# Four loads of x with a semaphore each, and the first batch of the context loaded a stage ahead

### What is the reference?

```python
x = x + L0_xattn(ctx, ctx, layernorm(x), mask_int, ...)      # 16 heads
x = x + L0_ffn(layernorm(x), ...)                            # 8 experts, top 2, 2 shared
x = x + L1_xattn(layernorm(x), ctx, ctx, mask_add, ...)      # 1 head
x = x + L1_ffn(layernorm(x), ...)
x = x + L2_xattn(layernorm(x), ctx, ctx, ..., lengths)       # 16 heads
x = x + L2_ffn(layernorm(x), ...)
x = x + L3_xattn(layernorm(x), ctx, ctx, ...)                # self-attention, then attention to ctx
x = x + L3_ffn(layernorm(x), ...)

def L0_xattn(values, keys, query, mask, Wv, Wk, Wq, Wo, bo):
    v, k, q = values @ Wv.T, keys @ Wk.T, query @ Wq.T       # split into 16 heads of 16
    energy = where(mask == 0, -1e20, einsum('nqhd,nkhd->nhqk', q, k))
    attn = softmax(energy / sqrt(16), axis=3)
    return einsum('nhqk,nkhd->nqhd', attn, v) @ Wo.T + bo
```

### What was edited?

The load of x is cut into four, each with a semaphore; the statistics of the first layer norm move from the block of constants into VectorE's program of L0a, where each four tiles wait for their piece. The block of constants waits for no load any more: TensorE waits for the weights and the context before its first projection, GpSimd for the rows of biases in `bias_parts`. The context's buffer 0 becomes resident (`ctx0`): it is loaded for L0a in the block of constants, and for L2a by the sync engine in L1f; L0a and L2a leave out that load. The order of issue at the start is x in four pieces, context, weights, rows of biases.

```diff
--- before.py
+++ after.py
@@ -176,15 +176,19 @@
 def constants(nc, k, dram):
 
     st = Stage(nc, "const")
-    built, link_v, loaded = st.sem("built"), st.sem("dve_step"), st.sem("loaded")
+    built, link_v = st.sem("built"), st.sem("dve_step")
+    k.x_loaded = [st.sem(f"x{q}_loaded") for q in range(4)]
+    k.weights_loaded, k.brow_loaded = st.sem("weights_loaded"), st.sem("brow_loaded")
     bits, mod8 = st.sb("row_i", [P, 1], I32), st.sb("row_mod_8", [P, 1], I32)
     with st.ctx, nc.Block() as block:
         @block.sync
         def _(sp):
-            sp.dma_start(k.x[:, :, :], dram["x"].rearrange("(t p) d -> p t d", p=P)).then_inc(loaded, 16)
-            sp.dma_start(k.attn_w[0][:, :, :], dram["attn_w"][:, AT_L0:AT_L0 + AW, :]).then_inc(loaded, 16)
-            sp.dma_start(k.attn_brow[:, :, :], dram["attn_brow"]).then_inc(loaded, 16)
-            sp.wait_ge(loaded, 3 * 16)
+            for q in range(4):
+                sp.dma_start(k.x[:, 4 * q:4 * q + 4, :], dram["x"].rearrange("(t p) d -> p t d", p=P)[:, 4 * q:4 * q + 4, :])\
+                  .then_inc(k.x_loaded[q], 16)
+            sp.dma_start(k.ctx0[:, :, :], dram["ctxT"][:, :, 0:S]).then_inc(k.weights_loaded, 16)
+            sp.dma_start(k.attn_w[0][:, :, :], dram["attn_w"][:, AT_L0:AT_L0 + AW, :]).then_inc(k.weights_loaded, 16)
+            sp.dma_start(k.attn_brow[:, :, :], dram["attn_brow"]).then_inc(k.brow_loaded, 16)
 
         @block.gpsimd
         def _(gp):
@@ -204,15 +208,12 @@
             link(nc.vector.tensor_scalar(mod8[:, :], bits[:, :], E - 1, None, ALU.bitwise_and))
             link(nc.vector.tensor_copy(k.row_expert[:, :], mod8[:, :]))
             link(nc.vector.tensor_copy(k.ident16[:, :], k.ident[:, :]))
-            v.wait_ge(loaded, 3 * 16)
-            for t in range(NT):
-                ins = nc.vector.bn_stats(k.stats[:, t, :], k.x[:, t, :])
-            link(ins)
 
 
 def bias_parts(nc, k, gp, st, stacked, in_q, in_k):
 
     link = Chain(gp, st.sem("bias_step"))
+    gp.wait_ge(k.brow_loaded, 16)
     parts = in_q[0:1, 0:NPART * 5, :].rearrange("o (n m) d -> o n m d", n=NPART)
     left = in_k[0:1, 0:2 * 5, :].rearrange("o h d -> o (h d)").bitcast(F32).rearrange("o (m d) -> o m d", m=5)
     link(nc.gpsimd.tensor_copy(parts[:, 0, :, :], k.attn_brow[:, :, :]))
@@ -364,6 +365,7 @@
     pair_mask, mask_row = jobs[0].mask == "pair", jobs[0].mask == "batch"
     cross = [b for b in range(n_jobs) if not jobs[b].kv_self]
     cross_no = {b: c for c, b in enumerate(cross)}
+    early = 0 if jobs[0].kv_self else 1
     if pair_mask:
         raw_loaded, mask_made = [sem(f"mask{i}_loaded") for i in range(2)], sem("mask_made")
 
@@ -373,7 +375,7 @@
     ROWS = 16 * BUF * (1 + mask_row)
 
     mv = st.sb("mv", [P, 4, NT])
-    ctxT = [st.sb(f"ctxT{i}", [P, KC, S]) for i in range(2)]
+    ctxT = [k.ctx0, st.sb("ctxT1", [P, KC, S])]
     xn = [st.sb(f"xn{i}", [P, QT, D]) for i in range(2)]
     xT = st.sb("xT", [P, KC, S])
     rest = [st.sb(f"rest{i}", [P, 2, S]) for i in range(2)]
@@ -446,6 +448,8 @@
         def _(sp):
             def load(b):
                 c, at = cross_no[b], jobs[b].at
+                if c < early:
+                    return
                 if c >= 2:
                     sp.wait_ge(v_ready, cross[c - 2] + 1)
                 sp.dma_start(ctxT[c % 2][:, :, :], dram["ctxT"][:, :, at * S:(at + 1) * S])\
@@ -597,8 +601,8 @@
 
             def project_k(b):
                 W, kv = jobs[b].W, kv_of(b)
-                if b in cross_no:
-                    pe.wait_ge(ctx_loaded[cross_no[b] % 2], 16 * (cross_no[b] // 2 + 1))
+                if b in cross_no and cross_no[b] >= early:
+                    pe.wait_ge(ctx_loaded[cross_no[b] % 2], 16 * (cross_no[b] // 2 + 1 - (early and not cross_no[b] % 2)))
                 for f in range(2):
                     for c in range(KC):
                         last = nc.tensor.matmul(pM2[0][:, f, :], W[:, WK * KC + c, f * P:(f + 1) * P], kv[:, c, :],
@@ -780,6 +784,8 @@
 
             if fused:
                 fuse_tensor(pe, pN[0], pN[1][:, 0, 0:KC])
+            if first_stage:
+                pe.wait_ge(k.weights_loaded, 32)
             if jobs[0].kv_self:
                 project_x(0)
                 project_q(0)
@@ -891,7 +897,14 @@
                     if i == 15 and b - 2 in out_no:
                         take_output(b - 2, 0)
 
-            layer_norm_scale(nc, k, v, Chain(v, ln_step), mv, sq_ready, sq_done)
+            link = Chain(v, ln_step)
+            if first_stage:
+                for t in range(NT):
+                    if t % 4 == 0:
+                        v.wait_ge(k.x_loaded[t // 4], 16)
+                    ins = nc.vector.bn_stats(k.stats[:, t, :], k.x[:, t, :])
+                link(ins)
+            layer_norm_scale(nc, k, v, link, mv, sq_ready, sq_done)
             normalise(0)
             normalise(1)
             if fused:
@@ -1510,6 +1523,8 @@
                   .then_inc(xn_stored, 16)
             for to, at, n in attn_next:
                 sp.dma_start(k.attn_w[to][:, 0:n, :], dram["attn_w"][:, at:at + n, :]).then_inc(attn_loaded, 16)
+            if L1:
+                sp.dma_start(k.ctx0[:, :, :], dram["ctxT"][:, :, 0:S]).then_inc(attn_loaded, 16)
             if not L2:
                 sp.wait_ge(experts_set, 1)
             if f.split:
@@ -1530,7 +1545,7 @@
                                  yk[c * T:(c + 1) * T, :].rearrange("(p t) d -> p t d", p=P)[:, 4 * q:4 * q + 4, :])\
                       .then_inc(back_loaded[q], 16)
             if attn_next:
-                sp.wait_ge(attn_loaded, 16 * len(attn_next))
+                sp.wait_ge(attn_loaded, 16 * (len(attn_next) + L1))
             if L3:
                 for q in range(4):
                     sp.wait_ge(combined, 8 * (q + 1))
@@ -2027,6 +2042,7 @@
         def sb(name, shape, dt=F32):
             return ctx.enter_context(nc.sbuf_tensor(name, shape, dt))
         self.x = sb("x_sb", [P, NT, D])
+        self.ctx0 = sb("ctx0_sb", [P, KC, S])
         self.attn_w = [sb(f"attn_w{i}_sb", [P, AW, D]) for i in range(2)]
         self.attn_bcol = sb("attn_bcol_sb", [P, 8 + KC])
         self.attn_brow = sb("attn_brow_sb", [1, 5, D])
```

### Where does the old version spend its time?

The page is one execution under the profiler, slowest core; times in us unless marked ns, Lnnn a source line. Parts: engine busy times, 40 slices in busy tenths (PEclk is TensorE's granted clock), DMA queues, the critical chain, the costliest instruction groups (busy, mean ns, idle before and its releaser), DMA issues. The chain is left out here.

```text
span 2502.5 us, 36537 instructions
## 1 busy us (share of the span) xinstructions
PE 2233.6 (89%) x13750; PEld 1759.3 (70%) x13750; DVE 959.0 (38%) x2244; ACT 762.2 (30%) x1729; POOL 496.9 (20%) x650
## 2 busy tenths in 40 slices
PE   4999889998889999996899599999976999998794
PEld 2565578996778899995565488899864666564673
DVE  5555252225433211105565422222224545565433
ACT  1444411221222232231456211111111454555121
POOL 3410001440000222211120112111201121120173
PEclk9999989998989999998899599999996999999697
DMA  7662204883121588765672411112115656761166
GB/s 153 103 85 34 73 22 138 269 277 116 42 95 50 177 270 271 261 232 118 80 87 28 183 49 67 68 68 106 67 69 63 78 73 75 90 73 44 62 192 199
DMA packets 128658, 288.17 MB, mean 115 GB/s; under 512 B 18945, under 2 KB 86789, under 8 KB 117734
## 3 DMA queue, kind: packets, MB, share of 16 engines
q1 hardware_dynamic: 113286, 248.74, 41.5%
q0 software_dynamic: 15200, 37.12, 4.6%
HBM read 207.28 MB, written 31.06 MB: 95 GB/s over the span
## 5 line engine op out<-in xcount | busy, mean ns | idle before, releaser
L1622 PE MATMUL L2f_pU<-L2f_tileT,L2f_weights 128*128 128x256 f32 (+1 forms) x1536 | 285.2, 347 | 2.6 <-DVE L2f_tileT L1707 2.6
L1622 PEld LDWEIGHTS L2f_pU<-L2f_tileT,L2f_weights 128*128 128x128 f32 x1536 | 254.9, 192 | 30.8 <-DVE L2f_tileT L1707 3.2
L847 DVE TENSOR_REDUCE L3a_negmax<-L3a_pN 128x2 f32<-128x512 f32 (+1 forms) x256 | 156.1, 621 | 157.1 <-PE L3a_pN L645 84.4
L1718 DVE TENSOR_TENSOR L2f_hidden<-L2f_gate,L2f_pU 128x256 f32<-128x256 f32 (+1 forms) x192 | 72.4, 377 | 328.7 <-ACT L2f_gate L1986 328.7
L1635 PE MATMUL L1f_pY<-L1f_weights,L1f_hidden 128*128 128x256 f32 x880 | 196.1, 379 | 0.0
L1991 ACT ACTIVATE L1f_hidden<-L1f_pU,L1f_weights 128x128 f32<-128x128 f32 (+1 forms) x304 | 109.5, 411 | 280.4 <-PE L1f_pU L1622 280.4
L1635 PEld LDWEIGHTS L1f_pY<-L1f_weights,L1f_hidden 128*128 128x128 f32 x880 | 164.9, 190 | 21.1
L959 ACT ACTIVATE L3a_probsT<-L3a_pT 128x512 f32<-128x512 f32 (+1 forms) x256 | 136.8, 547 | 84.9 <-PE L3a_pT L675 44.2
L1622 PE MATMUL L1f_pU<-L1f_tileT,L1f_weights 128*128 128x128 f32 (+1 forms) x960 | 142.1, 306 | 0.0
L1635 PE MATMUL L2f_pY<-L2f_weights,L2f_hidden 128*128 128x256 f32 x640 | 142.0, 379 | 0.0
L1986 ACT ACTIVATE L2f_gate<-L2f_pU 128x256 f32<-128x256 f32 (+1 forms) x192 | 66.8, 348 | 239.3 <-PE L2f_pU L1622 239.3
(11 more groups left out here) (671 smaller groups left out, 3989.0 us busy)
## 6 DMA issues: line engine op xcount, KB each, us to landing
L1f_weights<-in_L1f_w SPq DMA_DIRECT2D x32, 1028.0 KB, 6.9
L1f_weights<-in_L1f_w SPq DMA_DIRECT2D x32, 1024.0 KB, 7.3
L0f_weights<-in_L0f_w SPq DMA_DIRECT2D x33, 768.0 KB, 5.4
L2f_weights<-in_L2f_w SPq DMA_DIRECT2D x8, 2048.0 KB, 7.9
L0f_weights<-in_L0f_w SPq DMA_DIRECT2D x33, 384.0 KB, 4.9
L3a_q<-L3a_partsq SPq DMA_DIRECT2D x96, 128.0 KB, 4.7
L3a_k<-L3a_partsk SPq DMA_DIRECT2D x96, 128.0 KB, 7.3
L3f_weights<-in_L3f_w SPq DMA_DIRECT2D x32, 384.0 KB, 3.9
```

Of the source, the lines that this page charges most:

```text
L847: nc.vector.tensor_reduce(negmax[b % 2][:, qt, h0:h0 + 2], pN[n % 2][:, :, 0:keys], AX.X, ALU.max, negate=True).then_inc(max_ready, 1)
L1622: last = nc.tensor.matmul(pU[q % NB][:, half, 0:n], w[:, at:at + P], rows, start=(c == 0), stop=(c == KC - 1))
L1718: nc.vector.tensor_tensor(hid[u.i % 2][:, g, 0:n], gate[q % 2][:, 0:n], pU[q % NB][:, 1, 0:n], ALU.mult).then_inc(h_ready, 1)
```

### What were the times without the change?

| | before |
|---|---|
| time, median of 3 (lowest to highest) | 2499.82 us (2498.41 to 2505.97) |
| profiled execution: time, span of the trace | 2504.16 us, 2502.5 us |
| mean granted clock of TensorE | 0.934 |
| busy: TensorE, VectorE, ScalarE, GpSimd | 89%, 38%, 30%, 20% |
| first work of L0a, of L2a (start of the layer norm) | 17.65 us, 1159.19 us |
| first matmul of L0a, of L2a | 21.17 us, 1163.10 us |
| first scores of L0a, of L2a | 45.10 us, 1183.08 us |

### Did it help?

About level: a run takes 0.38% less time than it did.

The kernel after takes 2493.87 us (median of 15 runs, 2487.15 to 2502.5). The kernel before, run beside it, took 2505.97 us (median of 15 runs, 2497.03 to 2512.63; the three runs known ahead are among them). The ratio is 0.9962, 95% interval 0.9950 to 0.9975: some 6 to 13 us faster. The two medians lie 12.1 us apart, a quotient of 0.9952, inside that interval.

A forecast was written before the change was run, and what follows sets the result against it. Dependence chains into L0a and L2a, with a barrier ending every stage, were taken to carry gains to the end: 6.9 + 2.6 = 9.5 us off 2499.8 gives 2490.3 us, 8 times in 10 between 2485.5 and 2496.0.

The forecast's parts named there:

- The start: Start of L0a: GpSimd waits only for the bias rows, landed at 12.7 instead of splitting from 19.64; 6.9 us won.
- Normalising beside the bias work: L0a: VectorE's normalising, from about 14.5 us, hides beside GpSimd's bias work; no time of its own counted.
- the term that failed: Start of L2a: TensorE's 3.96 us wait for the context goes; 2.6 us counted, between 2.1 and 3.9.
- The way to a slower time: Granted clock falls differently after the shift: two more 62.6-us slices at eight tenths, some 7 us each, 2504 us; slower 0.04.

### Why the gain came out as forecast in sum, and its terms did not

**The cause.** The gain is the start of the first attention stage, L0a, where the load of x, the weights, the context and the rows of biases are each waited for only where they are used. With that part alone, L2a (the attention of the third layer) loading its context itself, the kernel runs at 0.9959 of the time before (interval 0.9946 to 0.9972), with only L2a's first context loaded a stage ahead at 0.9999 (0.9986 to 1.0012). In the traces the first scores of L0a come at 36.49 instead of 45.10 us. Before, the block of constants ended only when all loads had landed (11.80 us) and VectorE's statistics (5.32 us) were made; GpSimd's split of the rows of biases into bfloat16 parts, which stands ahead of its cut of k into such parts, began at 19.64 us. After, it waits for its own rows alone and begins at 12.33 us, and its cut of k at 23.39 instead of 32.04.

**The sum.** The prediction took 6.9 us from the start and 2.6 us from L2a, 9.5 us of 2499.8 or a ratio of 0.9962. The measured ratio is 0.9962. That is luck: the start brought 8.7 to 9.2 us, as the root in the layer norm of the next stage, L0f, shows it, and L2a 0.4 to 0.8, so two terms missed in opposite directions and the sum proves neither. The forecast of a time, 2490.3 us, also rested on too low a base: it subtracts from 2499.8, the median of three runs, while 15 runs of the same kernel gave 2505.97, 6.2 us more. The median after, 2493.87, lies inside the forecast range of 2485.5 to 2496.0; the ratio applied to the base of 15 runs, 0.9962 x 2505.97 = 2496.4, lies just above it.

**The start: mechanism right, term too small.** Forecast were 6.9 us by an earlier bias split, with the bias rows landed at 12.7; they landed by 12.33, which gives 7.3. A further 1.3 us came from the transfer of the split biases, which the cut of k waits for: 4.18 us from its issue at 27.86 to the cut of k before, 2.85 us from 20.54 after. Before, it went out 2.3 us behind the first transfers that stack k, at 25.60; after, 3.7 us behind them. In the run that loads x by one transfer instead of four, those transfers of k went out 0.8 us behind it, and it took 4.64 us. That it met less traffic after the change is read from these distances; no run tested it alone. Together this is 8.65 us at the cut of k and 8.6 us at the first scores.

That the scores follow this cut is seen in their distance from k's middle part, which the cut makes: 12.45 us before (32.65 to 45.10), 12.49 after (24.00 to 36.49), 12.54 with the start's change alone. The stack of q was issued only 7.95 us sooner: after the change it waited 0.7 us for the projection of q, which took 3.50 us instead of 1.97, at a granted clock of 0.54 instead of 1.00, and with the start's change alone it waited 1.7 us. In neither did that lengthen the distance by more than 0.1 us. The prediction had no such wait. At the root of L0f's layer norm the whole change shows 9.2 us and the start alone 8.7.

**Normalising beside the bias work: wrong picture, no cost in the sum.** The prediction let VectorE's normalising, from about 14.5 us, hide beside GpSimd's bias split. It began at 12.48 us and took 7.90 us for four instructions; with the split moved behind GpSimd's cuts of the first two batches the same four took 1.38 us, and the first scores came 3.6 us earlier still, by this, by GpSimd's own earlier start and by TensorE's clock together (1.97 us at a granted clock of 1.00 for the projection of q, instead of 3.50 at 0.54). So it doesn't hide, it is held; the sum didn't suffer, as the scores of the kernel after follow the cut of k. This is also why the four pieces of x matter: with x in one load the layer norm's steps fell into the split and the first scores came 2.4 us later.

The Trainium skill's page "SBUF — State Buffer", section "SBUF: two separate sides", says that VectorE and GpSimd take a shared pair of ports by an exclusive lock for a whole instruction, when VectorE runs in a two-port mode, or reads two SBUF inputs while GpSimd's instruction reads SBUF too. The trace with x in one load agrees: a VectorE step with two SBUF inputs, 0.17 us in the kernel after, took 2.53 us beside a GpSimd instruction of 2.60 and ended with it.

**L2a: the term that failed.** For the wait for the context that goes, the prediction counted 2.6 us, from a slack of the sync engine of 2.1 us ahead of the first transfer of q, and 3.9 us if that engine isn't the limit. The stage became 0.4 to 0.8 us shorter. The issue of q did move by 2.0 us (13.08 us after the stage's first issue before, 11.07 after). But q's issue isn't what the scores follow. In all traces of L2a the first scores come 15.7 to 15.9 us after the first transfer that stacks k: 15.81 before, 15.76 after, 15.73 with only L2a's context loaded ahead, 15.78 with the rows of ones of three batches issued behind the stacks instead of ahead. Twelve transfers of 128 KB lie between; the view of the DMA engines in the kernel after from 1160 to 1189 us (40 slices, busy tenths and GB/s) shows them nine tenths busy or more in nearly every slice, at some 118 GB/s:

```profile
DMA  2799999999999999999999999999999999999998
GB/s 33 196 194 121 126 119 113 126 112 119 109 106 129 122 106 129 120 110 127 120 110 127 120 110 124 119 113 129 113 114 129 112 121 126 110 120 123 114 290 251
```

So only the slack ahead of k's first transfer counts: the 1.0 us of idling before it and the 0.6 us of one issue less, 1.6 us, which is what the first scores gained; the 0.5 us between k and q was counted and brings nothing. Of the 1.6 us the stage kept 0.4 to 0.8 (220.6 to 221.0 us from root to root in the four traces with the context ahead and L2a otherwise as in the kernel after, 221.4 in the two without). The traces show where the rest went. At the first scores of the second batch the gain is still 1.7 us (35.51 instead of 37.22 us after the stage's first issue). Then the next projection of q takes 3.41 instead of 2.85 us, at a granted clock of 0.53 instead of 0.58 from those scores to its end, and the one after it 2.18 instead of 1.99:

```profile
1198.56 2.85 PE L594 MATMUL L2a_pM<-L2a_xT,attn_w_sb 128*128 128x256 f32 x8
```

before, and after:

```profile
1190.56 3.41 PE L598 MATMUL L2a_pM<-L2a_xT,attn_w_sb 128*128 128x256 f32 x8
```

The two projections together take 5.59 to 5.98 us in the four traces with the context ahead and 4.84 and 4.87 in the two without. TensorE, done sooner with its first projections, had sat idle ahead of the first scores for 6.96 instead of 4.64 us; that this is why the clock stays low longer was not tested. The prediction counted no such loss. What was tried, fewer rows of ones ahead, brought the first scores forward by 2.1 us and lengthened the stage by 3.8 us, since the rows then landed behind the full queue.

**The way to a slower time.** A fall of the granted clock after the shift was named as the risk. The profiled execution of the kernel after shows a case of it, in L3f 4.5 us more at 0.80 instead of 0.81, and in L0f 1.8 us more at 0.95 instead of 0.96. But with the start's change alone it is 195.0 us in L3f and 330.1 in L0f, against 194.6 and 329.7 before, with nearly the same shift. The traces don't tie it to the change.

### What carries over to other kernels?

When a block at the start waits for all its loads together, look for the engine with the longest serial work behind it and let it wait for its own few bytes. A wait of the busiest engine that ends with a load is worth only as much as the next full queue lets through: here 3.96 us of TensorE's wait for the context became 1.6 us at the first scores and less than can be timed at the end. For gains of a few tenths of a per cent, take the base from many runs, and compare stages, not spans, of single traces.

### What did the runs show of the hardware?

- Some of VectorE's instructions last until GpSimd's instruction beside them ends: four normalising instructions took 7.90 us beside the bias split, whose instructions use a single partition, and 1.38 us without it; a step of 128x16 took 2.53 us instead of 0.17. The statistics were not held: with x in one load the last of them ran beside the split, and all 16 kept to 0.41 to 0.43 us each.
- TensorE's clock shows in one projection of eight matmuls in L0a: 1.97 us at a granted clock of 1.00 (the level of 2.4 GHz), and 3.75 us at 0.50 (that of 1.2 GHz) with x in one load. In the kernel after TensorE had been idle for 3.15 us shortly before, and it took 3.50 us at 0.54; with the bias split moved away it had not, and it took 1.97 us at 1.00.
- Transfers within SBUF that stack 128 KB each ran at about 118 GB/s with the DMA engines busy at nine tenths or more, while the loads of x and the weights in the kernel before brought 350 to 437 GB/s in most slices. A small row that is issued behind them lands late: rows of ones issued by 1176.7 us had landed by 1189.85.
- Single executions of unchanged stages differ by several us (L3a 410.8 to 417.1, L3f 193.3 to 199.1), more than half of what this change brings.
